# Gated cross-attention and feed-forward block: the last group's feed into layer three cut in four, and three weight sums of the second chunk in later slots

## The chip, the cores and the metric

One core of one Trainium2 chip runs the kernel. The metric is the device time of one execution in microseconds (us). It is the median of several executions.

## The reference, cut to what matters

The input x holds 4096 tokens (2 batches of 2048) of 512 features, and the context holds 128 keys for each batch. The block computes

```
x = x + tanh(g_xattn) * attention(layernorm(x), ctx)        # 16 heads of 32, 128 keys
h = layernorm(x)
h = relu(s0 * [h, -h] @ W0) * 2                             # 512 -> 2048, weights +1 or -1
h = relu(s1 * h @ W1) * 2                                   # 2048 -> 2048, weights +1 or -1
x = x + tanh(g_ffn) * s2 * h @ W2                           # 2048 -> 512, weights +1 or -1
```

The weights k0, k1 and k2 come as booleans and are turned into signs on the chip. All of x is written back in float32. Layer three in this text is the last product, h @ W2.

## The kernel before, in words

**Chunks and slots.** The tokens go through in 16 chunks of 256 (two tiles t of 128 tokens). Every engine walks through the same list of 44 slots for each chunk f from 0 to 15 (SLOTS): slots 0 to 7 are layer one (L0), slots 8 and 9 feed layer three with the last group of the chunk before (L2P), and slots 10 to 43 are layer two in four groups of output features (q from 0 to 3), seven steps for each group, with the feeds of the group before (L2, two halves h) ahead of the last two steps. A group takes slots 10 to 16, then 17 to 25 (its feed in 22 and 23), then 26 to 34 (feed in 31 and 32), then 35 to 43 (feed in 40 and 41). Each engine's program is written out in order, and an engine waits on semaphores that the others raise. The work of the attention of the next chunk is woven into these slots (WEAVE): scores S of unit u in slot 10 + 2u, the split of the probabilities PS in slot 11 + 2u, the product with the values PV in slot 15 + 2u, for eight units u from 0 to 7; then the transposes of the result CT in slots 28 and 30, the output projection WO in 31 and 33, the second layer norm N2 and its transposes T2 in 32 to 35, and the first norm and transposes of the chunk after that in 36 to 40.

**Layer two in seven products.** From the second chunk (f = 1) on layer two is a Strassen product of 2 by 2 blocks. Its seven steps are named P1, P2, P6, P5, P7, P4, P3 in the order in which they run. It needs four sums of weight blocks for each group, which VectorE makes once (`weight_step(q, step)`, steps 1 to 4, lines 983 to 994). Those not made in the first chunk come in slots of the second, by the table LATE_WEIGHTS: in each slot VectorE does the feed-forward item first, then the weight step, then the finish of the chunk before (slot 9), then the woven attention items. TensorE waits in the second chunk at step P1 of group q for all four sums of the group (`w1_made[q]`); for group 3 that is slot 35.

**The hidden values of layer three.** h1 is kept as a high and a low half (float16). VectorE makes the low half in four parts for each group, each after ScalarE has made the high one, and counts them in `h1_lo`: part 0 is features h = 0, tile t = 1 (done after P2), part 1 is h = 1, t = 0 (after P7), part 2 is h = 1, t = 1 (after P4), part 3 is h = 0, t = 0 (after P3). For part 3 VectorE first adds the bank of P3 to C12 (line 841), ScalarE writes the high half (line 682), and VectorE the low half (line 849).

**The end.** After the last slot of the last chunk TensorE calls `second_feed(GROUPS - 1, h, CHUNKS - 1)` for both h, which waits for all four parts and then issues 8 matmuls of 512 columns for each h: first h = 0 for both tiles, then h = 1 for tile 0 and for tile 1. `l2_last` is raised after each tile's last matmul; VectorE (`finish`, line 904) then scales the bank and adds it to R, and SyncE stores the tile (line 409).

**Who uses what.** The transposes of the probabilities (PS) and of the attention result (CT) are DMA transposes issued by SyncE in slot order; GpSimd adds the two halves of each PV result (line 473) and adds the bias to x in the CT slots (line 443).

Of the kernel before, what the change touches and what calls it, by code (L numbers as in the profile page):

```python
# [5 lines left out]
P = 128  # L6


def gated_block_kernel(nc: bass.Bass, x, ctx, g_xattn, g_ffn, Wq, Wk, Wv, Wo, bq, bk, bv, bo,
# [17 lines left out]
    TT = CHUNK // P  # L27
    CHUNKS = TOKENS // CHUNK
# [20 lines left out]
    PAIRS = FT // 2  # L49
    GROUPS = PAIRS // 2  # L50
# [12 lines left out]

    PLAIN = [(0, (0, 1)), (0, (2, 3)), (0, (4, 5)), (0, (6, 7)), (1, (0, 1, 2)), (1, (3, 4, 5)), (1, (6, 7))]
    PLAIN_ENDS = (3, 6)

    SLOTS = [("L0", i, 0) for i in range(PAIRS)] + [("L2P", GROUPS - 1, h) for h in range(2)]
    for q in range(GROUPS):
# [28 lines left out]
    for woven_in, later in ((QUERIES, 0), (QUERIES_0, 3)):  # L97
        for g in range(G):
            woven_in.setdefault(1 + 2 * g + later, []).extend([(1, ("Q", g)), (1, ("QS", g))])
        for g, slot in enumerate((3 + later, 5 + later, 13, 17)):  # L100
            woven_in.setdefault(slot, []).append((1, ("QL", g)))
    QUERIES_0[0] = [(1, (kind, t)) for kind in ("N1", "T1") for t in range(TT)]
    LOOP_ITEMS = [item for where in (QUERIES, WEAVE) for slot in sorted(where) for _, item in where[slot]]

    def woven(s, f):
# [22 lines left out]
    for k in range(U + 2):  # L128
# [12 lines left out]
    FIRST_FFN = {0: ("W0", 1), 1: ("W0", 2), 3: ("W0", 3), 5: ("VP", 1)}  # L141
    LATE_WEIGHTS = ({6: (0, 0), 11: (1, 0), 13: (0, 1), 16: (0, 2), 18: (2, 0), 20: (0, 3), 22: (1, 1), 24: (0, 4),
                     26: (1, 2), 28: (3, 0), 30: (1, 3), 32: (1, 4), 34: (2, 1), 36: (2, 2), 38: (2, 3), 40: (3, 1)},
                    {11: (2, 4), 15: (3, 2), 19: (3, 3), 23: (3, 4)})

    ON_PE = ("Q", "S", "PV", "WO")
    LOOP_BANK = {item: 5 + n % 3 for n, item in enumerate(i for i in LOOP_ITEMS if i[0] in ON_PE)}
# [11 lines left out]
    with es:  # L159
        def sb(name, shape, dt):  # L160
            return es.enter_context(nc.sbuf_tensor(name, shape, dt))

        def sem(name):
            return es.enter_context(nc.semaphore(name))

        def pair_of(name):
# [4 lines left out]
        W2 = sb("W2", [P, FT, D], f8)  # L171
# [27 lines left out]
        h1 = sb("h1", [P, 2, 2, 4, CHUNK], f16)  # L199
# [30 lines left out]
        banks = [es.enter_context(nc.psum_tensor(f"bank{n}", [P, 512], f32)) for n in range(8)]  # L230
# [34 lines left out]
        l1_done, l1_copy, l1_sum, h1_hi, h1_lo = (sem(n) for n in (  # L265
            "l1_done", "l1_copy", "l1_sum", "h1_hi", "h1_lo"))
        l2_done, l2_last, out_ready = sem("l2_done"), sem("l2_last"), sem("out_ready")
# [3 lines left out]
        NU, NT, NG, NX = U, TT, G, 3 * TT  # L271
        NP, NL1, NC, NH, NL2 = PAIRS, 7 * GROUPS, 3 * GROUPS, 4 * GROUPS, 2 * GROUPS
        CUT = {"T1": 0, "CT": TT, "T2": 2 * TT}

        def nth(chunk, per_chunk, n):

            return chunk * per_chunk + (n + 1)
# [8 lines left out]
        def wait_apart(engine, semaphore, value):  # L286

            engine.wait_ge(semaphore, value)
            engine.nop(nofuse=True)
# [23 lines left out]
        def _(sp):  # L313
# [69 lines left out]
            def keep_x1(a):  # L383
                sp.wait_ge(x1_ready, nth(a, NT, NT - 1))
                sp.dma_start(R_flat, X_flat).then_inc(r_copied, 16)
# [18 lines left out]
            store(CHUNKS - 2)  # L404
            sp.wait_ge(out_stored, nth(CHUNKS - 2, 16, 15))
            keep_x1(CHUNKS - 1)
            for t in range(TT):
                sp.wait_ge(out_ready, nth(CHUNKS - 1, NT, t))
                sp.dma_start(out.rearrange("(c p t) d -> c p t d", p=P, t=TT)[CHUNKS - 1, :, t],
                             R[:, t, :]).then_inc(out_stored, 16)  # L410
            sp.wait_ge(out_stored, (CHUNKS - 1 + TT) * 16)
# [74 lines left out]
        def _(act):  # L486
# [138 lines left out]
            def plain_half(q, half):  # L625

                act.wait_ge(l1_done, nth(0, NL1, 7 * q + PLAIN_ENDS[half]))
                if q >= 2 and half == 0:
                    act.wait_ge(l2_done, 2 * (q - 2) + 2)
                nc.scalar.activation(h1[:, q % 2, 0, 2 * half:2 * half + 2, :],  # L630
                                     banks[half][:, :].rearrange("p (j n) -> p j n", j=2), ACT.Relu)\
                    .then_inc(h1_hi, 2)

            def feed(slot, f):
# [16 lines left out]
                if kind == "L1" and f == 0:  # L651
                    if s in PLAIN_ENDS:
                        plain_half(n, PLAIN_ENDS.index(s))
                    return
# [45 lines left out]
        def _(dve):  # L700
# [152 lines left out]
            def plain_rest(q, half):  # L853

                dve.wait_ge(h1_hi, 4 * q + 2 * half + 2)
                V_.scalar_tensor_tensor(out=h1[:, q % 2, 1, 2 * half:2 * half + 2, :],
                                        in0=banks[half][:, :].rearrange("p (j n) -> p j n", j=2), scalar=0.0,
                                        in1=h1[:, q % 2, 0, 2 * half:2 * half + 2, :], op0=ALU.max,
                                        op1=ALU.subtract).then_inc(h1_lo, 2)

            def feed(slot, f):
# [15 lines left out]
                if kind == "L1" and f == 0:  # L877
                    if s == PLAIN_ENDS[0] + 1:
                        plain_rest(n, 0)
                    if s == PLAIN_ENDS[1]:  # L880
                        plain_rest(n, 1)
# [17 lines left out]

            def finish(f):  # L900
                dve.wait_ge(r_copied, nth(f, 16, 15))
                for t in range(TT):
                    dve.wait_ge(l2_last, nth(f, NT, t))
                    V_.scalar_tensor_tensor(out=R[:, t, :], in0=banks[3 + t][:, :], scalar=fin,
                                            in1=R[:, t, :], op0=ALU.mult, op1=ALU.add)\
                        .then_inc(out_ready, 1)
# [122 lines left out]
        def _(pe):  # L1029
            mm, turn = nc.tensor.matmul, nc.tensor.transpose  # L1030
# [110 lines left out]
            def attend(item, a):  # L1141
                kind, n = item
                if kind not in ON_PE:
                    return
                batch = a // PER_BATCH
                before, since = user_before(LOOP_ITEMS, LOOP_BANK, item), a
                if before is None and a >= 2:
                    before, since = [i for i in LOOP_ITEMS if LOOP_BANK.get(i) == LOOP_BANK[item]][-1], a - 1
                if before is not None:
                    pe.wait_ge(*released(before, since))  # L1150
                bank = banks[LOOP_BANK[item]]
                if kind == "Q":
                    if n == 0:
                        pe.wait_ge(crossed[0], nth_sent(a, NX, 0))
                        pe.wait_ge(crossed[1], nth_sent(a, NX, 1))
                    queries(n, bank)
                if kind == "S":
                    g, t = divmod(n, TT)
                    if n == 0 and a == 1:
                        pe.wait_ge(k_stacked, 64)  # L1160
                    if t == 0:
                        pe.wait_ge(q_stacked[g % 2], nth_sent(a, NG, g, 32))
                    for j in range(4):
                        last = mm(bank[:, j * P:(j + 1) * P], Qst[:, g % 2, j, t * P:(t + 1) * P],  # L1164
                                  Kst[:, 4 * g + j, batch, :], start=True, stop=True)
                    last.then_inc(s_done, 1)
                if kind == "PV":
                    pe.wait_ge(p_crossed[n % 2], nth_sent(a, NU, n))
                    weighted(n, bank, batch)
                if kind == "WO":  # L1170
                    pe.wait_ge(crossed[n % 2], nth_sent(a, NX, TT + n))
                    projected(n, bank)
# [84 lines left out]
            def second_feed(q, h, f, once=False):  # L1257
                if h == 0:
                    wait_apart(pe, h1_lo, nth(f, NH, 4 * q + 3))
                if q == 0 and h == 0 and once:  # L1260
                    pe.wait_ge(w2_made, 1)
                    pe.wait_ge(v_float, BATCHES)
                if q == 0 and h == 0 and not once:
                    wait_apart(pe, out_ready, nth(f - 1, NT, NT - 1))
                for t in range(TT):
                    for jj in range(2):
                        w2 = W2[:, 2 * q + jj + h * PAIRS, :]
                        hi, lo = (h1[:, q % 2, hl, 2 * h + jj, t * P:(t + 1) * P] for hl in range(2))
                        mm(banks[3 + t][:, :], hi, w2, start=q == 0 and h == 0 and jj == 0, stop=False)  # L1269
                        last = mm(banks[3 + t][:, :], lo, w2, start=False,  # L1270
                                  stop=q == GROUPS - 1 and h == 1 and jj == 1)
                    if q == GROUPS - 1 and h == 1:
                        last.then_inc(l2_last, 1)
                if not (q == GROUPS - 1 and h == 1):
                    last.then_inc(l2_done, 1)
                else:
                    pe.nop(nofuse=True).then_inc(l2_done, 1)
# [4 lines left out]
            for f in range(CHUNKS):  # L1282
                for s, slot in enumerate(SLOTS):
                    kind, q, h = slot
# [5 lines left out]
                    if f < CHUNKS - 1:  # L1290
                        for ahead, item in woven(s, f):
                            attend(item, f + ahead)
            for h in range(2):
                second_feed(GROUPS - 1, h, CHUNKS - 1)


# [31 lines left out]
```

## Time and profile before

| | us |
|---|---|
| median of 3 runs | 1574.0 (1572.46 to 1574.11) |
| the profiled execution, its own time | 1570.58 |
| its span, first to last instruction | 1568.8 |
| TensorE busy | 1523.2 (97%) |
| VectorE busy | 938.5 (60%) |
| ScalarE busy | 672.3 (43%) |
| GpSimd busy | 169.1 (11%) |
| mean granted TensorE clock | 0.996 of full speed |

The chain of work that ended last lies 87% on TensorE, 6% on VectorE, 3% on ScalarE, 2% on transfers. The busy tenths of TensorE are 9 in nearly every fortieth of the span; they are 6, 7 and 8 in the first three slices and 8 in the last. A tenth row can't show a stall of one or two microseconds; those are read from the waits and from the order of instructions in time.

### The profile page before, as it was taken

The numbers are of one execution on the slowest core, as the hardware profiler recorded it, in microseconds if no ns is written. First come the engines' busy times: TensorE is split into PE (matmuls) and PEld (weight loads), VectorE is DVE, ScalarE is ACT, GpSimd is POOL, SyncE is SP. The second block draws the span as 40 slices with busy tenths as digits, with TensorE's granted clock in tenths as the row PEclk, the third lists the DMA queues.
The fourth block names the chain that finished last, engine by engine and source line by source line (L and its number), as shares of the span: only waits on it lengthen the run. The fifth ranks groups of instructions, "written<-read, shape, count | busy, mean of one in ns | idle before, by whom it ended". The sixth has DMA issues, their size and how long they took to land.

```text
span 1568.8 us, 46139 instructions
## 1 busy us (share of the span) xinstructions
PE 1523.2 (97%) x19872; PEld 1300.0 (83%) x19872; DVE 938.5 (60%) x1938; ACT 672.3 (43%) x1568; POOL 169.1 (11%) x273
## 2 busy tenths in 40 slices
PE   6798999999999999999999999999999999999998
PEld 4586888888988888898988888888898888889887
DVE  5877775656556565655656566465655656565441
ACT  3442342534535254452635445253553525345231
POOL 2202001020100202001020100101010010101000
PEclk9999999999999999999999999999999999999999
DMA  8443133242424334253442524333242432314100
GB/s 255 121 103 60 42 95 69 79 79 57 87 59 99 62 81 83 52 98 56 95 69 62 95 50 102 63 88 69 62 89 52 102 66 82 82 47 98 28 29 15
DMA packets 278227, 120.96 MB, mean 77 GB/s; under 512 B 243464, under 2 KB 259848, under 8 KB 277896
## 3 DMA queue, kind: packets, MB, share of 16 engines
q1 hardware_dynamic: 275960, 117.48, 34.6%
q8 instruction: 157, 2.57, 0.7%
q10 hardware_dynamic: 2064, 0.53, 0.2%
q14 instruction: 46, 0.38, 0.1%
HBM read 37.76 MB, written 16.78 MB: 35 GB/s over the span
## 4 chain that ended last, share of the span: by engine, by line
PE 87%; DVE 6%; ACT 3%; DMA 2%; issue 2%; SPq 0%; POOL 0%; DVEq 0%; ACTq 0%; POOLq 0%
PE bank L1252 22%; PE bank L1253 22%; PE bank L1219 7%; PE bank L1220 7%; PE bank L1269 6%; PE bank L1270 6%; PE bank L1136 2%; PE bank L1137 2%; PE bank L1138 2%; PE bank L1120 2%; PE bank L1121 2%; PE bank L1122 2%; ACT Pf L526 1%; PE bank L1164 1%; DMA PT<-Phl 1%
## 5 line engine op out<-in xcount | busy, mean ns | idle before, releaser
L1252 PE MATMUL bank<-H,W 128*128 128x128 f16 x6720 | 778.3, 219 | 8.3 <-ACT C L619 6.7
L1253 PE MATMUL bank<-H,W 128*128 128x128 f16 x6720 | 778.0, 219 | 0.0
L1252 PEld LDWEIGHTS bank<-H,W 128*128 128x128 fp8e5 x6720 | 655.3, 98 | 20.8 <-ACT C L619 12.3
L1253 PEld LDWEIGHTS bank<-H,W 128*128 128x128 fp8e5 x6720 | 657.4, 98 | 7.1
L1219 PE MATMUL bank<-hT,W 128*128 128x256 f16 x1024 | 226.8, 273 | 3.5 <-DVE hT L742 1.9
L1220 PE MATMUL bank<-hT,W 128*128 128x256 f16 x1024 | 226.8, 272 | 0.0
L526 ACT ACTIVATE Pf<-bank,nmax 128x128 f32<-128x128 f32 x512 | 145.9, 368 | 139.1 <-DVE nmax L801 137.4
L1269 PE MATMUL bank<-W,h 128*128 128x512 fp8e5 x512 | 194.0, 379 | 1.6 <-DVE h L849 1.6
L1270 PE MATMUL bank<-W,h 128*128 128x512 fp8e5 x512 | 194.0, 379 | 0.0
L473 POOL TENSOR_TENSOR attn<-pvs 128x128 f32<-128x128 f32 x120 | 75.6, 630 | 1002.8 <-DVE pvs L814 1002.8
L841 DVE TENSOR_TENSOR C<-bank,C 128x256 f32<-128x256 f32 x180 | 76.2, 423 | 161.8 <-ACT C L619 89.9
L619 ACT ACTIVATE C<-bank 128x256 f32<-128x256 f32 x180 | 69.7, 387 | 212.8 <-PE bank L1253 212.8
L805 DVE SCALAR_TENSOR_TENSOR Phl<-Pf,Phl 128x512 f16<-128x512 f32 x120 | 82.5, 688 | 91.7 <-ACT Phl L604 91.6
L836 DVE TENSOR_TENSOR H<-Fp,H 128x896 f16<-128x896 f32 (+1 forms) x128 | 135.2, 1058 | 0.8 <-ACT H L610 0.8
L644 ACT ACTIVATE Fp<-bank 128x512 f32<-128x512 f32 x128 | 76.4, 597 | 90.2 <-PE bank L1220 88.9
L615 ACT ACTIVATE H<-Fp 128x896 f16<-128x896 f32 x120 | 113.3, 944 | 1.8 <-DVE Fp L872 1.7
L849 DVE SCALAR_TENSOR_TENSOR h<-C,h 128x256 f16<-128x256 f32 x180 | 76.4, 424 | 61.2 <-ACT h L682 29.6
L1219 PEld LDWEIGHTS bank<-hT,W 128*128 128x128 fp8e5 x1024 | 100.2, 98 | 15.4 <-issue 4.0
L1220 PEld LDWEIGHTS bank<-hT,W 128*128 128x128 fp8e5 x1024 | 100.2, 98 | 11.4
L801 DVE TENSOR_REDUCE nmax<-bank 128x4 f32<-128x512 f32 x128 | 87.5, 683 | 17.7 <-PE bank L1164 16.6
L1269 PEld LDWEIGHTS bank<-W,h 128*128 128x128 f16 x512 | 50.0, 98 | 53.1 <-issue 1.7
L1270 PEld LDWEIGHTS bank<-W,h 128*128 128x128 f16 x512 | 50.0, 98 | 51.3
(129 smaller groups left out, 1911.3 us busy)
## 6 DMA issues: line engine op xcount, KB each, us to landing
Qst<-q_bounce SPq DMA_DIRECT2D x120, 128.0 KB, 2.8
Y<-in_x_dram SPq DMA_DIRECT2D x16, 512.0 KB, 3.8
R<-X SPq DMA_DIRECT2D x16, 512.0 KB, 3.5
q_bounce<-Qhl SPq DMA_DIRECT2D x120, 64.0 KB
out_dram<-R SPq DMA_DIRECT2D x15, 512.0 KB, 2.7
W<-in_L_ffn_k_dram SPq DMA_DIRECT2D x8, 512.0 KB, 8.2
W<-in_L_ffn_k_dram SPq DMA_DIRECT2D x2, 1024.0 KB, 18.7
PT<-Phl SPq DMA_TRANSPOSE x120, 3.1
```

The source lines that it names most:

```text
L526: last = nc.scalar.activation(Pf[:, n % 2, j * P:(j + 1) * P], bank[:, j * P:(j + 1) * P], ACT.Exp, bias=nmax[:, n % 2, j:j + 1], scale=1.0)
L615: nc.scalar.activation(H0[:, 0, i], Fp[:, i % 3, 1:8, :], ACT.Copy).then_inc(l0_hi, 1)
L644: nc.scalar.activation(Fp[:, n % 3, 0:4, :], banks[n % 3][:, :].rearrange("p (b n) -> p b n", b=4), ACT.Relu)\
L801: V_.tensor_reduce(nmax[:, n % 2, :], bank[:, :].rearrange("p (j k) -> p j k", j=4), AX.X, ALU.max, negate=True).then_inc(s_max, 1)
L805: V_.scalar_tensor_tensor(out=Phl[:, n % 2, 1, :], in0=Pf[:, n % 2, :], scalar=PS, in1=Phl[:, n % 2, 0, :], op0=ALU.mult, op1=ALU.subtract)\
L836: V_.tensor_tensor(H0[:, 1, i, rows, :], Fp[:, i % 3, of, :], H0[:, 0, i, rows, :], ALU.subtract)\
L1219: mm(o, w, hT[:, k, :], start=k == 0, stop=False)
L1220: last = mm(o, w, hT[:, KT + k, :], start=False, stop=k == KT - 1)
L1252: mm(o, w, H0[:, 0, i, b_of, :], start=first, stop=False, skip_group_check=True)
L1253: last = mm(o, w, H0[:, 1, i, b_of, :], start=False, stop=i == PAIRS - 1, skip_group_check=True)
L1269: mm(banks[3 + t][:, :], hi, w2, start=q == 0 and h == 0 and jj == 0, stop=False)
L1270: last = mm(banks[3 + t][:, :], lo, w2, start=False, stop=q == GROUPS - 1 and h == 1 and jj == 1)
```

## The change

In the second chunk three weight sums (steps 2, 3 and 4 of group 3) are called in slots 25, 29 and 33 and no longer in 15, 19 and 23. At the end of the kernel the two calls of `second_feed` are replaced by four pieces of four matmuls, each with its own wait for one part of h1: (h, t) = (1, 0) waits for part 1, (1, 1) for part 2, (0, 1) for part 0, (0, 0) for part 3. Tile 1 is now finished and stored before tile 0.

```
+    LAST_FEED = [(1, 0, 1), (1, 1, 2), (0, 1, 0), (0, 0, 3)]
...
                      26: (1, 2), 28: (3, 0), 30: (1, 3), 32: (1, 4), 34: (2, 1), 36: (2, 2), 38: (2, 3), 40: (3, 1)},
-                    {11: (2, 4), 15: (3, 2), 19: (3, 3), 23: (3, 4)})
+                    {11: (2, 4), 25: (3, 2), 29: (3, 3), 33: (3, 4)})
...
-            for t in range(TT):
-                sp.wait_ge(out_ready, nth(CHUNKS - 1, NT, t))
+            for n, t in enumerate((1, 0)):
+                sp.wait_ge(out_ready, nth(CHUNKS - 1, NT, n))
                 sp.dma_start(out.rearrange("(c p t) d -> c p t d", p=P, t=TT)[CHUNKS - 1, :, t],
                              R[:, t, :]).then_inc(out_stored, 16)
...
             def finish(f):
                 dve.wait_ge(r_copied, nth(f, 16, 15))
-                for t in range(TT):
-                    dve.wait_ge(l2_last, nth(f, NT, t))
+                for n, t in enumerate((1, 0) if f == CHUNKS - 1 else (0, 1)):
+                    dve.wait_ge(l2_last, nth(f, NT, n))
...
-            for h in range(2):
-                second_feed(GROUPS - 1, h, CHUNKS - 1)
+            for h, t, part in LAST_FEED:
+                pe.wait_ge(h1_lo, nth(CHUNKS - 1, NH, 4 * (GROUPS - 1) + part))
+                for jj in range(2):
+                    w2 = W2[:, 2 * (GROUPS - 1) + jj + h * PAIRS, :]
+                    hi, lo = (h1[:, (GROUPS - 1) % 2, hl, 2 * h + jj, t * P:(t + 1) * P] for hl in range(2))
+                    mm(banks[3 + t][:, :], hi, w2, start=False, stop=False)
+                    last = mm(banks[3 + t][:, :], lo, w2, start=False, stop=h == 0 and jj == 1)
+                if h == 0:
+                    last.then_inc(l2_last, 1)
```

## Rows read from the trace of the kernel before

**Rows 1.** The page's costliest group, with TensorE's idle time before it.
```profile
L1252 PE MATMUL bank<-H,W 128*128 128x128 f16 x6720 | 778.3, 219 | 8.3 <-ACT C L619 6.7
```

**Rows 2.** Chain that ended last, at its end: start us, us, what.
```profile
1560.41 0.43 DVE C L841
1560.87 0.42 ACT h L682
1561.32 0.43 DVE h L849
...
1561.89 0.38 PE bank L1269
```

**Rows 3.** Timeline of the last 10 us: start us, us, engine, line, operation, [idle before].
```profile
1558.97 0.42 DVE L849 SCALAR_TENSOR_TENSOR h<-bank,h 128x256 f16<-128x256 f32 x1 [3.91 <-ACT h L677]
...
1560.03 0.22 PE L1252 MATMUL bank<-H,W 128*128 128x128 f16 x1
...
1560.09 0.22 PE L1253 MATMUL bank<-H,W 128*128 128x128 f16 x1
...
1564.76 1.53 DVE L904 SCALAR_TENSOR_TENSOR R<-bank,c,R 128x512 f32<-128x512 f32 x2 [3.01 <-PE bank L1270]
...
1565.12 0.38 PE L1270 MATMUL bank<-W,h 128*128 128x512 fp8e5 x1
```

**Rows 4.** Busy time in the second and third chunk, from finish to finish (L904).
```profile
200.06:296.38 96.32, 92.67 (x1258) 79.73 (x1257) 63.54 (x124) 41.58 (x98) 10.54 (x16) 1.00 0.31 73
296.38:389.08 92.70, 92.41 (x1258) 79.65 (x1257) 55.33 (x119) 41.91 (x98) 9.78 (x16) 1.00 0.37 76
```

**Rows 5.** TensorE in the timeline of the second chunk, where it had stood still.
```profile
210.81 0.23 PE L1252 MATMUL bank<-H,W 128*128 128x128 f16 x1 [0.62 <-ACT C L619]
...
221.64 0.23 PE L1252 MATMUL bank<-H,W 128*128 128x128 f16 x1 [2.34 <-ACT C L619]
...
236.47 0.22 PE L1252 MATMUL bank<-H,W 128*128 128x128 f16 x1 [0.61 <-DVE h L849]
```

**Rows 6.** TensorE's waits in the third chunk: total, times, longest.
```profile
PE bank L1252 <- ACT C L619: 0.3, 1, 0.3
```

**Rows 7.** VectorE in the second chunk: the three sums that the change moves.
```profile
214.87 2.28 DVE L986 SCALAR_TENSOR_TENSOR W<-W 128x2048 fp8e5<-128x2048 fp8e5 x1
...
224.05 2.28 DVE L990 TENSOR_TENSOR W<-W 128x2048 fp8e5<-128x2048 fp8e5 x1
...
232.57 2.28 DVE L994 TENSOR_TENSOR W<-W 128x2048 fp8e5<-128x2048 fp8e5 x1
```

**Rows 8.** Third chunk, timeline of VectorE, GpSimd and TensorE at slots 25 to 35.
```profile
331.00 0.68 DVE L805 SCALAR_TENSOR_TENSOR Phl<-Pf,Phl 128x512 f16<-128x512 f32 x1
...
334.69 1.27 POOL L443 TENSOR_TENSOR X<-Y,bo_b 128x512 f32<-128x512 f32 x1
...
335.98 0.69 DVE L789 TENSOR_TENSOR xs<-attn,xs 128x512 f16<-128x512 f32 x1 [1.56 <-ACT xs L591]
...
336.57 0.19 PE L1129 MATMUL bank<-V,PT 128*128 128x65 f16 x1
...
347.05 0.42 DVE L849 SCALAR_TENSOR_TENSOR h<-bank,h 128x256 f16<-128x256 f32 x1 [0.69 <-ACT h L677]
...
350.81 0.22 PE L1252 MATMUL bank<-H,W 128*128 128x128 f16 x1
```

**Rows 9.** Last unit's DMA transpose: landing in the second chunk, then issue and landing in the third.
```profile
DMA to landing us min/median/max: 3.1/3.1/3.1
...
L377 SPq DMA_TRANSPOSE PT<-Phl x1: 1235/1235/1235, 331.8 to 331.8; - x1
DMA to landing us min/median/max: 4.4/4.4/4.4
```

**Rows 10.** First chunk: a weight sum of VectorE and a bias addition of GpSimd together.
```profile
144.85 1.26 POOL L443 TENSOR_TENSOR X<-Y,bo_b 128x512 f32<-128x512 f32 x1
144.87 3.39 DVE L990 TENSOR_TENSOR W<-W 128x2048 fp8e5<-128x2048 fp8e5 x1
```

## The prediction

> **What bounds the kernel now.** I read the page's groups first, then the chain of waits at its end, the timeline of the last 10 us, the busy time by chunk, TensorE's waits in two chunks, and last the timelines of single engines around the slots that the table names. TensorE sets the time: its costliest group, 6720 matmuls, was kept waiting 8.3 us in all [rows 1], and most of the rest of its instructions follow one another without a gap. So a change that takes no matmul away can only bring back time in which TensorE stands still. The reader is to see two such places. The first is the end: the last layer-two matmul is issued at 1560.09, then comes the addition on VectorE (0.43), the high half on ScalarE (0.42) and the low half on VectorE (0.43), and layer three begins at 1561.89 [rows 2, 3]. The second is the second chunk. From finish to finish it takes 96.32 us, the third 92.70, with 92.67 and 92.41 us of TensorE busy, so 3.62 us more of the clock at nearly equal work, while VectorE is busy 63.54 against 55.33 [rows 4]. In it TensorE stood still 0.62, 2.34 and 0.61 us [rows 5]; in the third chunk once, 0.3 us [rows 6].
>
> **The end: what four pieces bring.** The last two matmuls of layer two are issued 0.06 us apart (1560.03 and 1560.09 [rows 3]; they overlap), so without a wait the first layer-three matmul would go out at 1560.09 + 0.06 = 1560.15 and not at 1561.89 [rows 2]. That is 1.74 us. Is there work to put there? The parts 0 and 1 were made long before, and part 2, the low half after P4, is ready at 1558.97 + 0.42 = 1559.39 [rows 3], 0.76 us ahead of 1560.15. The sixteen matmuls are issued (1565.12 - 1561.89) / 15 = 0.215 us apart [rows 2, 3], so twelve of them last 2.58 us, to 1562.73. The fourth piece needs part 3, which is ready at 1561.32 + 0.43 = 1561.75 [rows 2], and the chain that makes it is not touched by the pieces, since they use neither VectorE nor ScalarE: 0.98 us to spare. The piece with the late part is the last, so its wait costs nothing. What stands behind it stays as it was: before, the two finishes of line 904 follow the twelfth and the sixteenth matmul (1564.76 and, with 1.53 for both, about 1565.54), and so they do after the change; one takes some 0.75, the piece between them 0.86. The stores follow them as before, only with tile 1 first and of the same size. The nop and the count that nobody waits for are gone, four waits that are met on arrival come in. Bounds: 1.74 at most; if each of the four waits cost TensorE the 0.14 us that the chain shows between the low half and the first matmul (1561.89 - 1561.75 [rows 2]), the gain is 1.74 - 4 x 0.14 = 1.2. Waits that are met on arrival stand ahead of most layer-two steps, and in the third chunk all gaps together are 92.70 - 92.41 = 0.29 us, of which 0.3 has another cause [rows 4, 6]; so I take 1.74.
>
> **The second chunk: what goes.** One sum takes 2.28 us of VectorE [rows 7]. The sum at 214.87 runs in slot 15, and the addition, the maximum and the copies behind it all come late; at 221.64 TensorE has waited 2.34 for ScalarE's copy of C11, because ScalarE stands in order behind the exponent of the scores that VectorE had not yet reduced. The whole price of one sum came out on TensorE. The one at 232.57 runs in slot 23, ahead of the low half of slot 24, for which TensorE waits 0.61 at 236.47. The one at 224.05 shows no wait of its own. By these rows 2.34 + 0.61 = 2.95 us goes; the upper bound is what the second chunk has over the third less the stall of slot 11, 3.62 - (0.62 - 0.3) = 3.3 [rows 4 to 6]. To choose between them I lay the third chunk beside the second, step by step by the starts of the same TensorE steps: the distance is 96.32 at slot 10, shrinks by 0.37 and 0.24 up to slot 17 (that is the sum of slot 11, which stays), by 2.29 at slot 19, by 0.76 at slot 26 and grows by 0.05 between. So 2.29 + 0.76 - 0.05 = 3.0 us belong to the three sums. I take that.
>
> **What comes in their place.** I put 2.28 us into the third chunk's VectorE timeline at each new slot and ask who is late. 2.28 overlaps its neighbour by 0.08, so what follows comes 2.2 to 2.3 later unless it has idle time before it.
>
> Slot 25: behind the sum stand the PV of unit 5, the low half of the last unit's probabilities (line 805, 331.00) and, behind that on SyncE, its DMA transpose. 331.00 + 2.27 + 0.68 = 333.95; SyncE issues about 0.13 later (331.8 after 331.68 [rows 8, 9]), so at 334.08. A landing takes 3.1 in the second chunk and took 4.4 in the third [rows 9]. With 3.1 the transposed tile is there at 337.2. TensorE comes for it at 336.57 [rows 8] and waits 0.6; with 4.4 it waits 1.9. A later sum could be cheaper by nothing here and dearer by no more than its 2.28. I take 0.6, as 3.1 is the landing where VectorE is late, which is this case.
>
> Slot 29: behind the sum stand the PV of unit 7, the addition of C22 (slot 30) and the second transpose. The copy at line 789 (335.98) has 1.56 us of idle time ahead of it [rows 8], which takes up the rest of the delay from slot 25 but for some 0.4, so the sum begins at about 337.0 and ends at 339.3. The PV of unit 7 comes 0.6 late anyhow. C22 comes 0.6 to 0.7 late and is wanted by P3 in slot 34; the output projection of tile 1 has about 2 us of cover. I take nothing.
>
> Slot 33: the sum follows the low half of slot 33, so it runs from 347.05 + 0.42 to 349.75, and TensorE asks for it at 350.81 in slot 35 [rows 8]: 1.06 us to spare, and both ends move with the 0.6. Behind it, the norm of tile 1 and its transposes come 1 to 1.5 late, for a transpose that layer one reads ten slots on. I take nothing. If that cover of 1.06 were gone, each missing tenth would cost a tenth.
>
> The Trainium skill has a rule that speaks against these slots (SBUF — State Buffer, section "Who interferes with whom"): a VectorE instruction with two inputs in SBUF and a GpSimd instruction that reads SBUF hold one another off for a whole instruction. The trace agrees: a sum that begins 0.02 us after a bias addition of 1.26 takes 3.39 and not 2.28 [rows 10].
>
> Here the bias addition of slot 28 runs in the third chunk from 334.69 to 335.96 [rows 8]; behind a later PV of unit 6 it comes 0.85 later and ends at 336.8, and the sum of slot 29 begins at 337.0. They miss one another by 0.2. If they met, the sum would be up to 3.39 - 2.28 = 1.1 longer.
>
> **The sum.** 1.74 at the end, plus 3.0, less 0.6: 4.1 us. The profiled execution took 1570.58 with a span of 1568.8; it would take 1566.4. That execution lies 3.4 below the median of the runs shown, 1574.0, so on the median I say 1569.9.
>
> **The rivals.**
>
> - The late sums cost more than I take: the landing takes 4.4, which costs 1.3 more, and the bias addition holds up the sum of slot 29 by 1.1. For it: 4.4 stands in the third chunk, in the very place. Against it: 3.1 in the second, and the covers of slot 30 to 33 would take most of the 1.1. The gain is 2.8 with the first, 1.7 with both: 1571.2 to 1572.3. Chance 0.2, of which 0.05 for both.
> - No wait at slot 29 at all, because the sum of slot 25 finds an earlier start (VectorE stands idle 0.3 to 0.6 in places ahead of it). The gain is 4.7, so 1569.3. Chance 0.12.
> - The end gives nothing: the four waits or the order of the stores take back what the pieces bring. For it only that the tail is a chain of single steps. The gain is the chunk's 2.4, so 1571.6. Chance 0.09.
> - Slower. VectorE works in order, and with a sum in each of slots 25, 29 and 33 it never catches up, so that TensorE pays each in full, as it did at 221.64 for the one of slot 15. It decides from the point where VectorE's backlog is above TensorE's lead at slot 35, 1.06 us. Price 3 x 2.28 = 6.84, against 3.0 + 1.74: 2.1 slower, 1576.1. For it: one of the three did cost its whole price before. Against it: VectorE has idle time in these slots, as the 1.56 ahead of line 789 [rows 8], and no scores are reduced there for which ScalarE would wait. Chance 0.06.
> - The change does not do what it says, the stalls of chunk two stay as they are (the sum of slot 11 alone is behind them) or move on into later slots. The gain is that of the end, 1.7: 1572.3. Chance 0.05.
>
> **How the numbers follow.** The forecast has 0.48. What a measurement of this kernel can tell from no change is about 0.2%, here 3.1 us. The forecast's 4.1 lies 1 us beyond it, so it gives 0.40 of its 0.48 to faster; the case without a wait gives 0.11; the costlier sums 0.06, the dead end 0.02, together 0.59 faster, rounded up to 0.6. Slower by over 0.2% can only come from the fourth rival, and from what I have not seen: 0.05. The rest is 0.35. The range runs from 1566.5 (a gain of 4.7, with some 3 us for how executions lie: the profiled one is 3.4 below the median) to 1573.0 (the costlier sums with both prices and 0.7 more); beyond it lie the slower case and some of the last.
>
> **What would show it.** At the end: the first layer-three matmul within 0.1 us of the last one of layer two, all sixteen 0.215 apart, no wait on the low half, and finish and store as far from the sixteenth as before. In the second chunk: 93.9 us from finish to finish; no waits of TensorE at slots 19 and 26, a new one of 0.6 ahead of the last PV, released by the transposed probabilities; the three sums at 2.28 each. I am wrong if a sum takes 3.4, if slot 35 waits for VectorE, or if the wait at slot 19 is still there.

## The result and the profile after

The changed kernel takes 1567.4 us (median of 7 runs, 1564.9 to 1569.5) against 1572.9 us for the kernel before in the same rounds. The ratio is 0.9966 with a 95% interval from 0.9957 to 0.9976, so 5.3 us less, with an interval of 3.8 to 6.8. The forecast was 4.1 us less, 1569.9, counted from the 1574.0 of before that was known then; counted from 1572.9 it would be 1568.8. The profiled execution took 1564.91 with a span of 1563.1, so 5.7 us less than the profiled one of before.

The end of the timeline, changed kernel (start us, us, engine, line, operation; L1301 and L1302 are the new pieces, L844, L685 and L852 are the lines 841, 682 and 849 of before, L907 is 904):

```profile
1555.05 0.42 DVE L852 SCALAR_TENSOR_TENSOR h<-bank,h 128x256 f16<-128x256 f32 x1 [3.91 <-ACT h L680]
...
1556.16 0.22 PE L1256 MATMUL bank<-H,W 128*128 128x128 f16 x1
1556.22 0.38 PE L1301 MATMUL bank<-W,h 128*128 128x512 fp8e5 x1
...
1557.40 0.43 DVE L852 SCALAR_TENSOR_TENSOR h<-C,h 128x256 f16<-128x256 f32 x1 [0.48 <-ACT h L685]
1559.09 1.53 DVE L907 SCALAR_TENSOR_TENSOR R<-bank,c,R 128x512 f32<-128x512 f32 x2 [1.27 <-PE bank L1302]
...
1559.87 1.12 SPq L412 DMA_DIRECT2D out_dram<-R  x2
```

The first layer-three matmul is issued 0.06 us after the last one of layer two, where 1.80 lay between them before [rows 2, 3]; the sixteen follow one another 0.216 us apart. The low half that took TensorE's time before now ends at 1557.83, while the pieces that don't need it run. The chain of waits at the end of the changed kernel (start us, us, what) has no VectorE step in it but the last:

```profile
1556.38 0.22 PE bank L1301
...
1559.62 0.23 PE bank L1302
1559.87 0.75 DVE R L907
```

The busy time of the changed kernel in the second and third chunk, finish to finish (us, then TensorE, its weight loads, VectorE, ScalarE, GpSimd, granted clock, transfers):

```profile
197.68:291.70 94.02, 92.67 (x1258) 79.67 (x1257) 64.45 (x123) 42.09 (x98) 9.81 (x16) 1.00 0.32 75
291.70:384.85 93.15, 92.52 (x1258) 79.66 (x1257) 55.45 (x120) 41.97 (x98) 9.80 (x16) 1.00 0.36 75
```

The second chunk has lost 2.30 us (96.32 to 94.02 [rows 4]) with TensorE equally busy. It is still 1.32 longer than the 92.70 of a chunk without sums. TensorE's waits in it are two (total, times, longest):

```profile
PE bank L1255 <- ACT C L622: 0.6, 1, 0.6
PE bank L1132 <- DMA PT<-Phl: 0.5, 1, 0.5
```

The first is that of the sum in slot 11, which stays; the waits of 2.34 and 0.61 [rows 5] are gone; the second is new. It is released by the DMA transpose of the last unit's probabilities.

These two figures do not add up to the 1.32: the first wait is there with 0.3 in a chunk without sums too [rows 6], and the list leaves out what is spread over short gaps. The starts of the same matmuls, counted from the first finish, give the whole cost. Against a second chunk with none of these sums beside scores (e4 below, 92.66), the PV of unit 1 starts 0.63 us later, those of units 2 to 6 0.71 or 0.72 (unit 6 at 37.04 against 36.33), that of unit 7 1.36 (41.51 against 40.15), and the chunk ends 1.36 later. So the sum in slot 11 costs 0.71 and the new wait 0.65. In the kernel before, the same comparison gives 0.61 up to unit 1, then 2.28 and 0.76 for the two stalls that are gone: 0.61 + 2.28 + 0.76 = 3.65, and 96.32 - 92.66 is 3.66. The last 0.10 of slot 11 does not show there; it comes where the long stall was.

**Where the profile's 5.7 us are.** Cut at the first finish, the two traces differ by 2.38 us ahead of it (200.06 [rows 4] and 197.68), where both kernels do the same; by 2.30 in the second chunk; and by 1.74 in the last stretch, between the finish of the chunk before the last and the last one's (1500.52 to 1564.76 before, 1496.59 to 1559.09 after, both read from line 904 or 907 in VectorE's timeline). The thirteen chunks between are 0.75 longer in the trace after (0.45 of it in the third); in the ten traces of this case they take between 1203.7 and 1205.7, without an order that the edits would explain (1204.1 before, 1204.9 and, in e8, 1204.4 in the changed kernel). The first term goes with TensorE's clock. Busy time by stretch of the kernel before (the third number from the end is the granted clock):

```profile
0.00:50.00 50.00, 33.24 (x224) 25.07 (x225) 30.11 (x72) 20.61 (x56) 14.51 (x27) 0.93 0.71 206
50.00:100.00 50.00, 41.78 (x341) 33.64 (x340) 38.09 (x83) 23.05 (x51) 3.70 (x9) 0.97 0.53 129
100.00:150.00 50.00, 45.70 (x421) 36.33 (x420) 38.37 (x47) 16.02 (x42) 7.80 (x10) 0.97 0.39 73
```

and of the changed kernel:

```profile
0.00:50.00 50.00, 32.41 (x231) 24.80 (x232) 31.05 (x75) 21.47 (x59) 14.79 (x27) 1.00 0.74 211
50.00:100.00 50.00, 41.87 (x355) 34.25 (x354) 39.52 (x82) 23.84 (x53) 3.46 (x8) 1.00 0.55 134
100.00:150.00 50.00, 44.24 (x415) 34.66 (x413) 38.25 (x50) 14.44 (x38) 8.30 (x11) 1.00 0.38 71
```

A mean under 1.00 is a stretch with parts at the lower level of 1.2 GHz. The view shows none in the trace after, but TensorE's rows do, a short one: from 15.09 to 17.22 us eleven matmuls have 0.42 us each on their rows where the same matmuls of e2 have 0.27.

```profile
15.09 0.42 PE L1124 MATMUL bank<-xT,Wq_hi 128*128 128x256 f16 x1
```

```profile
15.10 0.27 PE L1121 MATMUL bank<-xT,Wq_hi 128*128 128x256 f16 x1
```

The second row is of e2, the only one of the ten traces with no such row in the first 200 us, and the one with the earliest first finish (196.68). The share of the clock in the 2.38 us is read from this order and from the absence of any edit there; no run changes the clock alone. So 4.04 us (2.30 and 1.74) is the most that these two traces let one put down to the change, and the question for the runs is whether the 5.3 of the medians hold more.

### The profile page after: what moved, and what is told of

Its sections match the earlier page's. It is cut to its first block, busy times and chain, and to the rows that moved or that the text cites. A ratio compares the mean times of both kernels' runs of the same rounds, so it can differ in the third digit from the quotient of the medians.

```text
span 1563.1 us, 46137 instructions
## 1 busy us (share of the span) xinstructions
PE 1518.9 (97%) x19872; PEld 1297.3 (83%) x19872; DVE 940.2 (60%) x1938; ACT 673.7 (43%) x1568; POOL 168.7 (11%) x273
## 4 chain that ended last, share of the span: by engine, by line
PE 80%; DVE 8%; ACT 6%; issue 3%; DMA 2%; POOL 0%; SPq 0%; ACTq 0%; DVEq 0%; POOLq 0%
PE bank L1255 19%; PE bank L1256 19%; PE bank L1222 7%; PE bank L1223 7%; PE bank L1272 6%; PE bank L1273 6%; ACT Pf L529 3%; DVE nmax L804 2%; PE bank L1139 2%; PE bank L1141 2%; PE bank L1140 2%; PE bank L1123 2%; PE bank L1124 2%; PE bank L1125 2%; DMA PT<-Phl 1%
## 5 line engine op out<-in xcount | busy, mean ns | idle before, releaser
L1273 PE MATMUL bank<-W,h 128*128 128x512 fp8e5 x504 | 191.0, 379 | 0.0
L1272 PE MATMUL bank<-W,h 128*128 128x512 fp8e5 x504 | 191.0, 379 | 0.0
L844 DVE TENSOR_TENSOR C<-bank,C 128x256 f32<-128x256 f32 x180 | 76.3, 424 | 159.4 <-ACT C L622 87.8
L622 ACT ACTIVATE C<-bank 128x256 f32<-128x256 f32 x180 | 69.9, 388 | 211.3 <-PE bank L1256 211.3
L852 DVE SCALAR_TENSOR_TENSOR h<-C,h 128x256 f16<-128x256 f32 x180 | 77.3, 430 | 60.7 <-ACT h L685 29.0
```

What stands on the lines that cost most here:

```text
L852: V_.scalar_tensor_tensor(out=h1_part(q, half, late, 1), in0=source, scalar=0.0, in1=h1_part(q, half, late, 0), op0=ALU.max, op1=ALU.subtr ...
L1273: last = mm(banks[3 + t][:, :], lo, w2, start=False, stop=q == GROUPS - 1 and h == 1 and jj == 1)
```

## The experiments

Theory A is that of the prediction: the gain is the two places where TensorE stood still. Rival B says that the change brings more. All stretches in the table are read from VectorE's timeline between the starts of the finish line (904 or 907), so they leave out the first 200 us, where the clock differs between executions. e3, e5 and e6 were run once each and are read from their traces alone.

| kernel | first finish at | second chunk | last stretch | ratio to before (95%) |
|---|---|---|---|---|
| before | 200.06 | 96.32 | 64.24 | |
| changed | 197.68 | 94.02 | 62.50 | 0.9966 (0.9957 to 0.9976) |
| e1, end alone | 199.56 | 96.35 | 62.50 | 0.9991 (0.9982 to 1.0001) |
| e2, sums alone | 196.68 | 94.04 | 64.24 | 0.9983 (0.9973 to 0.9994) |
| e3, one sum in 15 | 201.22 | 95.57 | 62.49 | |
| e4, sums early | 205.98 | 92.66 | 62.49 | 1.0000 (0.9990 to 1.0009) |
| e5, one sum in 26 | 200.65 | 93.92 | 62.49 | |
| e6, late part second | 199.69 | 93.98 | see below | |
| e7, no sum with scores | 200.89 | 93.21 | 62.49 | 0.9966 (0.9954 to 0.9979) |
| e8, changed again | 201.02 | 94.03 | 62.50 | 0.9969 (0.9957 to 0.9981) |

### The two parts alone: e1 and e2

```
e1:  the changed kernel with
-                    {11: (2, 4), 25: (3, 2), 29: (3, 3), 33: (3, 4)})
+                    {11: (2, 4), 15: (3, 2), 19: (3, 3), 23: (3, 4)})
e2:  the kernel before with
-                    {11: (2, 4), 15: (3, 2), 19: (3, 3), 23: (3, 4)})
+                    {11: (2, 4), 25: (3, 2), 29: (3, 3), 33: (3, 4)})
```

> The four pieces alone, the sums stay in slots 15, 19 and 23. Theory A (the gain is the two places where TensorE stood still, 1.74 us at the end and 2.3 in the second chunk; the other 1.6 us between the two profiled spans is TensorE's clock in the first 200 us, which is no part of the change): first layer-three matmul within 0.1 us of the last of layer two, 1.74 us less at the end, second chunk 96.3 us from finish to finish, ratio 0.999. Rival B (the change brings more than its two places, 5 to 6 us, some of it ahead of the second chunk): a gain of 2.5 us or more here or with the sums alone, also where the clock is granted in full in both.

> The three sums in slots 25, 29 and 33 alone, the end as before. Theory A: second chunk 94.0 us from finish to finish instead of 96.3, waits of TensorE of 0.6 (slot 12 to 14) and 0.5 (transposed probabilities) in it, the wait of 1.6 us at the end is still there; gain 2.3 us, ratio 0.9985. Rival B: 3.5 us or more.

Measured: e1 has the last stretch of the changed kernel (62.50) and the second chunk of before (96.35); e2 the reverse, 64.24 and 94.04. The parts don't touch one another. Their ratios, 0.9991 and 0.9983, multiply to 0.9974, which is 4.1 us of 1572.7. Each interval holds theory A's number (0.999 and 0.9985), and e1's holds no change at all. A gain of 2.5 us at the end (0.9984) lies inside e1's interval too, just, and 3.5 us for the sums (0.9978) inside e2's; so the medians alone do not shut rival B out. In the traces, nothing behind the first finish is shorter beyond the two places: the thirteen chunks between take 1204.4 in e1 and 1204.1 in e2, against 1204.1 before. Ahead of it, where neither has an edit, the first finish comes at 196.68 in e2, with the clock granted in full, and at 199.56 in e1, with means of 0.97 in three stretches of 50 us.

### One sum back in slot 15: e3

```
-                    {11: (2, 4), 25: (3, 2), 29: (3, 3), 33: (3, 4)})
+                    {11: (2, 4), 15: (3, 2), 29: (3, 3), 33: (3, 4)})
```

> The changed kernel with one sum (step 2 of group 3) back in slot 15 and the other two in 29 and 33. Theory A (VectorE's delay reaches TensorE through ScalarE, which stands behind the exponents of the scores): the wait of 2.3 us at slot 19 is back whole, the wait of 0.5 for the transposed probabilities is gone, second chunk 94.0 + 2.3 - 0.5 = 95.8 us. Rival C (the stall came from three sums together, VectorE being overloaded): with one sum there the wait is under 1 us, chunk 94.5 or less.

Measured: 95.57, with the wait back whole. (The 95.8 expected took 0.5 off for the transposed probabilities; by distance that wait costs 0.65, and of the sum in slot 11 only 0.61 shows ahead of the long wait, as before.) VectorE, ScalarE and TensorE in the timeline of e3:

```profile
216.03 2.28 DVE L989 SCALAR_TENSOR_TENSOR W<-W 128x2048 fp8e5<-128x2048 fp8e5 x1
...
219.38 0.42 DVE L844 TENSOR_TENSOR C<-bank,C 128x256 f32<-128x256 f32 x1
...
220.63 0.69 DVE L804 TENSOR_REDUCE nmax<-bank 128x4 f32<-128x512 f32 x1
```

```profile
219.84 0.42 ACT L685 ACTIVATE h<-C 128x256 f16<-128x256 f32 x1 [3.66 <-DVE C L844]
221.35 1.14 ACT L529 ACTIVATE Pf<-bank,nmax 128x128 f32<-128x128 f32 x4 [1.09 <-DVE nmax L804]
222.36 0.40 ACT L622 ACTIVATE C<-bank 128x256 f32<-128x256 f32 x1
```

```profile
222.82 0.23 PE L1255 MATMUL bank<-H,W 128*128 128x128 f16 x1 [2.35 <-ACT C L622]
```

One can follow the 2.28 us from engine to engine. The addition to C12 and the maximum of the scores come behind the sum; ScalarE, which works in order, waits 3.66 for the first and 1.09 for the second, and only then gets to copy C11 (L622), for which TensorE has waited 2.35. So it is this one sum in this slot, and not three of them together: rival C falls. The stall at slot 26 (0.61 before) does not come back, so it belonged to one of the two sums that are still away, and of these the one in slot 19 is followed by 1.48 us of idle time of VectorE in the trace before; it was the one in slot 23.

### The sums in the first chunk: e4

```
-    ... 38: (2, 3), 40: (3, 1)},
-                    {11: (2, 4), 25: (3, 2), 29: (3, 3), 33: (3, 4)})
+    ... 38: (2, 3), 40: (3, 1), 41: (2, 4), 42: (3, 2), 43: (3, 3)},
+                    {33: (3, 4)})
```

> The changed kernel with step 4 of group 2 and steps 2 and 3 of group 3 in slots 41 to 43 of the first chunk, and only step 4 of group 3 in the second, in slot 33. Theory A: the second chunk has none of its waits (0.6 and 0.5) and takes 92.7 us, 1.3 less than 94.0; the first chunk is unchanged if VectorE's idle time in slots 41 to 43 holds 6.8 us of sums, and up to 2 us longer if it doesn't. So a gain on the changed kernel of 1.3 us, or a loss of up to 1. Rival D (the slots of a chunk's end are as tight as those with scores): each of the three costs TensorE 1 us or more, the kernel is slower than the changed one by 2 or more.

Measured: the second chunk is what theory A said, 92.66, but the kernel is as slow as before (1.0000), and the first finish is at 205.98. TensorE ahead of the second chunk's layer one, in the changed kernel and then in e4:

```profile
175.37 0.27 PE L1222 MATMUL bank<-hT,W 128*128 128x256 f16 x1 [1.63 <-DVE h L859]
```

```profile
182.35 0.37 PE L1222 MATMUL bank<-hT,W 128*128 128x256 f16 x1 [5.40 <-DVE h L859]
```

The wait has grown by 3.8 us. VectorE in e4 just before it:

```profile
177.11 2.29 DVE L997 TENSOR_TENSOR W<-W 128x2048 fp8e5<-128x2048 fp8e5 x1
179.32 2.29 DVE L989 SCALAR_TENSOR_TENSOR W<-W 128x2048 fp8e5<-128x2048 fp8e5 x1
181.52 0.69 DVE L859 SCALAR_TENSOR_TENSOR h<-bank,h 128x512 f16<-128x512 f32 x1
```

Two sums stand ahead of the last low half (L859), and layer one may not overwrite its bank until that is made. Nor is this all. The matmul at 182.35 has 0.37 us on its row and not 0.27. Busy time of e4 in two stretches behind the wait:

```profile
182.00:186.00 4.00, 3.65 (x22) 2.73 (x23) 2.40 (x2) 0.39 (x1) 0.00 (x0) 0.61 0.00 0
186.00:190.00 4.00, 4.00 (x40) 3.58 (x37) 2.95 (x8) 2.38 (x5) 0.00 (x0) 1.00 0.02 4
```

After 5.4 us of standing still the clock was granted at 0.61 in the first of these stretches: rows of 0.42, so of 1.2 GHz, up to 184.65, and 22 matmuls, where the stretch of e8 that begins as far ahead of its own first layer-one matmul (178.71) has 34. After the wait of 1.6 us in e8 the same matmuls have 0.27 on their rows. What the low clock cost is read from the distance between the first layer-one matmul and the first finish: 205.98 - 182.35 = 23.63 us in e4, and 22.31 in the changed kernel (197.68 - 175.37), in e8 and in the kernel before. That is 1.3 us. So against the kernel before, e4 loses 3.8 and 1.3 and gains 3.66 (96.32 to 92.66) and 1.75. The 0.3 left lies well inside the interval of the ratio, about 1.5 us each way. My theory had named neither loss and expected a gain of 1.3 on the changed kernel or a loss of up to 1; rival D, slower than the changed one by 2 us or more, is right. But it is two of the sums that cost and not three: the sum in slot 43 stands behind L859. That is what e7 uses.

### One slot later: e5

```
-                    {11: (2, 4), 25: (3, 2), 29: (3, 3), 33: (3, 4)})
+                    {11: (2, 4), 26: (3, 2), 29: (3, 3), 33: (3, 4)})
```

> The changed kernel with the first of the three sums in slot 26 instead of 25, so behind the low half of the last unit's probabilities and not ahead of it. Theory A (the 0.5 us wait for the transposed probabilities is that low half 2.2 us late and nothing else): the wait is gone, second chunk 93.5 us instead of 94.0. Rival E (VectorE's delay costs TensorE about 0.5 wherever it is put between slots 25 and 29, by another late item): chunk 94.0, with a wait for something else.

Measured: 93.92. TensorE's waits in the second chunk of e5 (total, times, longest):

```profile
PE bank L1255 <- ACT C L622: 0.6, 1, 0.6
PE bank L1139 <- DMA xT<-xs: 0.4, 1, 0.4
```

The wait for PT is gone, as theory A said, and one of 0.4 for xT, which it did not say, stands in its place: rival E is right on the sum. The output projection of tile 0 now waits for the transpose of the attention result. VectorE in e5 shows why:

```profile
236.54 2.54 DVE L989 SCALAR_TENSOR_TENSOR W<-W 128x2048 fp8e5<-128x2048 fp8e5 x1
...
241.39 1.08 DVE L792 TENSOR_TENSOR xs<-attn,xs 128x512 f16<-128x512 f32 x1 [1.01 <-ACT xs L594]
```

The copy ahead of that transpose starts later and takes 1.08 us instead of 0.69 [rows 8]. GpSimd's bias addition runs at that moment, in e5:

```profile
240.66 1.26 POOL L446 TENSOR_TENSOR X<-Y,bo_b 128x512 f32<-128x512 f32 x1
```

The addition ends at 241.92 and the copy 0.55 later, at 242.47, which fits a copy that stood until the addition was over. At 0.69 it would have been over 0.39 us earlier.

But the changed kernel has the same copy with 1.08 us and no such wait, so this is not the whole cause. In e5 the projection's first matmul goes out at 245.82, 3.35 us after the copy's end (in e7 also 3.35). In the changed kernel the copy ends at 239.25, so the transposed tile would be there at about 242.60. TensorE came for it at 242.95, but only because it had stood 0.65 for the probabilities; without that it would have come at 242.30 and waited 0.3. By the same distances the new wait of e5 costs 0.55: 0.3 because TensorE is no longer late, and 0.25 because the copy ends that much later. This is why removing one wait gained 0.10 us and not 0.5.

### The late part as the second piece: e6

```
-    LAST_FEED = [(1, 0, 1), (1, 1, 2), (0, 1, 0), (0, 0, 3)]
+    LAST_FEED = [(1, 0, 1), (0, 0, 3), (1, 1, 2), (0, 1, 0)]
```

with finish and store in the order tile 0, tile 1.

> The changed kernel with the piece that needs the last part of h1 as the second of the four (order (1,0), (0,0), (1,1), (0,1)), tile 0 finished first. Theory A (the end gains because three pieces of 0.86 us cover 1.6 us of the chain of the last part): one piece covers, so TensorE waits 1.74 - 0.86 = 0.9 us ahead of the second piece and the stretch from the finish of the chunk before to the last finish is 62.5 + 0.9 = 63.4 us. Rival F (the gain at the end came from the split waits as such, or from the order of the stores): 62.5 us, or 64.2.

Measured, TensorE and VectorE in the timeline of e6:

```profile
1557.66 0.38 PE L1302 MATMUL bank<-W,h 128*128 128x512 fp8e5 x1
1558.67 0.39 PE L1301 MATMUL bank<-W,h 128*128 128x512 fp8e5 x1 [0.64 <-DVE h L852]
...
1561.48 0.75 DVE L907 SCALAR_TENSOR_TENSOR R<-bank,c,R 128x512 f32<-128x512 f32 x1 [0.90 <-PE bank L1302]
```

The fifth matmul is issued 1.01 after the fourth and not 0.215, so the wait is 0.8 us (0.64 of it counted as idle). The second finish starts 64.09 after the finish of the chunk before (1497.39), in the changed kernel 63.28 (1559.87, the second of the two in the chain above, less 1496.59): 0.81 longer, where 0.9 was expected. My text had taken 62.5, which runs to the first of the two finishes, so its 63.4 compares with nothing. Read to the first finish e6 gives 62.44, the number of rival F, but there the first finish follows the eighth matmul and the wait, and not the twelfth matmul. The comparison to the second finish counts, and the distance from the finish of the chunk before to the end of the span agrees: 67.3 us in e6 (1564.7 - 1497.39), 66.5 in the changed kernel (1563.1 - 1496.59). With the waits still split, and with one piece to cover the chain instead of three, half of the end's gain is gone. So the gain comes from the cover; rival F falls.

### No sum beside scores, and the changed kernel again: e7 and e8

```
-    ... 38: (2, 3), 40: (3, 1)},
-                    {11: (2, 4), 25: (3, 2), 29: (3, 3), 33: (3, 4)})
+    ... 38: (2, 3), 40: (3, 1), 43: (2, 4)},
+                    {26: (3, 2), 29: (3, 3), 33: (3, 4)})
```

> The changed kernel with step 4 of group 2 taken out of slot 11 of the second chunk and put into slot 43 of the first, behind the last low half of layer two's values, and step 2 of group 3 in slot 26 instead of 25. Theory A (a sum costs TensorE nothing where VectorE is idle for 2.3 us afterwards; it is idle 2.7 us there): no waits but one of 0.3 in the second chunk, 92.7 us, and the wait of 1.6 us ahead of layer one at the end of the first chunk stays as it is: 1.3 us less than the changed kernel. Rival D (a sum in the first chunk's end is paid by TensorE, as the 5.4 us wait with three of them): that wait is longer by 1 to 2.3 us and the gain on the changed kernel nil or negative.

> The changed kernel once more, on the chip and in the rounds of e7. Theory A: second chunk 94.0 us, last stretch 62.5 us, whatever the clock does in the first 150 us; the ratio is 0.9974 (4.1 us), with the interval of the first measurement reaching it. Rival B (5.3 us or more are the change's): 0.9966 or less again.

Measured: in e7 the sum of group 2 runs in VectorE's idle time at the end of the first chunk, and the wait ahead of layer one stays 1.6 (TensorE's waits up to 201 us in e7):

```profile
PE bank L1222 <- DVE h L859: 1.6, 1, 1.6
```

The second chunk takes 93.21, 0.82 less than in e8, with 0.3 for C11 and 0.4 for xT. Theory A's 92.7 missed the xT wait, which e5 had not yet shown; it costs 0.55 here too (93.21 - 92.66). On the clock e7 and e8 can't be told apart: 1567.32 and 1567.40, 0.9966 and 0.9969. The 0.82 us is seen in the traces alone.

e8 repeats 94.03 and 62.50 to a hundredth. Its ratio is 0.9969, 4.9 us, with 3.0 to 6.8; A's 0.9974 lies inside, and so does B's 0.9966.

## Why the prediction was right or wrong

- **The end, 1.74.** Measured: 1.74 (64.24 to 62.50), in the changed kernel, e1 and e8 alike. The four waits cost nothing: the first matmul is 0.06 behind, not 0.14 four times. e6 shows that the cover is what pays.
- **What goes in the second chunk, 3.0, and what comes, 0.6.** Together 2.4; measured 2.30 (96.32 to 94.02), and 2.28 from before to e2. By distance 2.28 + 0.76 = 3.04 went. The wait that was to come at slot 29 came there, for the reason given: 0.5 in the list, 0.65 by distance, 0.6 forecast. Not in the forecast are the 0.10 us of the sum in slot 11 that show only once the long stall is gone: 3.04 - 0.65 - 0.10 = 2.29. e3 shows the path by which the old stall arose.
- **The covers of slots 29 and 33.** They held: no wait of TensorE behind them. But two steps of the working for slot 29 missed. The first took only the sum as able to meet a bias addition, and the neighbours of the sum as keeping their durations. The sum did take 2.28, yet its neighbours met the additions. VectorE and GpSimd in the changed kernel:

```profile
238.17 1.08 DVE L792 TENSOR_TENSOR xs<-attn,xs 128x512 f16<-128x512 f32 x1 [1.01 <-ACT xs L594]
239.18 2.28 DVE L993 TENSOR_TENSOR W<-W 128x2048 fp8e5<-128x2048 fp8e5 x1
...
242.82 1.23 DVE L852 SCALAR_TENSOR_TENSOR h<-C,h 128x256 f16<-128x256 f32 x1 [0.48 <-ACT h L677]
```

```profile
237.44 1.27 POOL L446 TENSOR_TENSOR X<-Y,bo_b 128x512 f32<-128x512 f32 x1
...
242.50 1.27 POOL L446 TENSOR_TENSOR X<-Y,bo_b 128x512 f32<-128x512 f32 x1
```

The copy takes 1.08 instead of 0.69, the low half 1.23 instead of 0.42, each until the addition beside it ends. Nobody on TensorE waits for either here. The second step is a cover that I did not name: that of the projection of tile 0 for its transpose. It held by luck: only the 0.65 us that TensorE had just stood for the probabilities hid it, and in e5 and e7, without that wait, TensorE stood 0.55 for the transpose.

- **The sum, 4.1, against 5.3 of the medians.** The interval (3.8 to 6.8) holds it, the repeat's too. By place the traces give 4.04 (2.30 and 1.74), the parts alone 0.9974. What the ratio has above this, 1.3 us (0.9 in the repeat), is not found in any stretch. The profiled execution came 1.5 us below its forecast of 1566.4: it gained the 2.38 ahead of the first finish and lost 0.75 in the thirteen chunks between. The clock moves the profile by amounts as large as the change: the first finish lies between 196.7 and 201.2 in the eight traces with no edit ahead of it. In the runs of the changed kernel the span was 1563.0 and 1563.1 where the mean clock was 1.0, and 1564.9 to 1567.7 where it was 0.996 or 0.997. A rival is that the change makes the full clock more frequent. Two of the first seven executions of the changed kernel had it and none of the six of e8, against one of 35 of the kernel before whose clocks are listed. It does not explain the rest: without those two the median of the changed kernel is 1567.85, still 5.05 below 1572.9, and e8 has 4.9 without any. So the 1.3 us stay open; the intervals allow that they are nothing.
- **The rivals.** The costlier sums: the transpose was issued at 235.99 and its first matmul went out at 239.19, so the landing took at most 3.2 and not 4.4; the sum of slot 29 took 2.28 and did not meet the bias addition. No wait at slot 29: the wait came. An end that gives nothing: e1 and e2 show it gives 1.74. The slower case did not show; e4 has its mechanism, VectorE behind with work that TensorE asks for, in another place and at 3.8 us, with 1.3 of clock on top that no rival had.

## What to carry to other kernels

Look for the last step of a chain that feeds a final group of matmuls, and issue first those that don't need it; count that their time is above the chain's (here 2.6 over 1.6), for with less the difference comes back as a wait. A long instruction on an engine that is 60% busy is free only where nothing behind it in its order is due: follow each of the two or three instructions after it to who waits for them, through engines that themselves work in order. Ask also what each wait hides: when it goes, TensorE comes earlier to everything behind it, and a cover that held before may be short, as in e5. And compare traces stretch by stretch, between two fixed points, before taking a difference of spans: here 2.4 of 5.7 us lay ahead of the first edit. A stall can also cost more than its length, when the clock falls behind it: 1.3 us on top of 3.8 in e4.

## What the runs showed that I had not expected

- The granted clock in the first 150 us differs between executions of the same instructions (0.93, 0.97 and 0.97 in three stretches of 50 us before, 1.00 in all three after, where only eleven rows show the lower level), and with it the first finish by up to 4.5 us (196.68 in e2, 201.22 in e3).
- One wait of 5.4 us of TensorE (e4, one trace) was followed by a stretch at a granted clock of 0.61 and one of 1.6 us (e8) by none. Length alone does not decide it: in e2 the first wait of all, 8.6 us, and one of 2.7 behind it are followed by matmuls with 0.27 on their rows.
- A VectorE instruction of 0.42 us took 1.23 beside a GpSimd addition of 1.27. The Trainium skill's rule (SBUF — State Buffer, section "Who interferes with whom") names two SBUF inputs on VectorE, beside a GpSimd instruction that reads SBUF, as the condition. The trace agrees: the low half from C and h has two such inputs, so has the copy from attn and xs, which took 1.08 and not 0.69, and the addition reads Y and bo_b.
- The two stretches that the argument rests on repeat to 0.06 us in different executions: 94.02, 94.04, 94.03 and, in e6, 93.98 for the second chunk, 62.49 or 62.50 for the last in seven traces. Not every stretch does: the third chunk took between 92.66 and 93.44 in the ten traces.
